# Eight 64x32 tiles in the attention loop, PSUM bank pairs as ring, plain fp32 FFN in half tiles

**Profiler page.** One profiled execution on the slowest core, in us unless ns is written; L12 is line 12 of the kernel. 1 busy time (PEld: TensorE's weight loads), 2 busy tenths in 40 slices (PEclk: granted clock), 3 DMA queues, 4 the chain that ended last, 5 costly groups with the idle time before them and its releaser, 6 DMA issues.

```text
span 145.4 us, 2926 instructions; the slowest of 8 cores (141.6 to 145.4 us)
## 1 busy us (share of the span) xinstructions
PE 127.3 (88%) x1134; PEld 59.2 (41%) x1134; DVE 105.9 (73%) x157; ACT 96.2 (66%) x145; POOL 66.4 (46%) x105
## 2 busy tenths in 40 slices
PE   5927689877996899899999989989999899999992
PEld 2316637555754525225322323322223223224991
DVE  5257926907996986787689989989989885462562
ACT  4032760539835685985989888988988989995000
POOL 8100000788809947954990961922996902000000
PEclk9999758999999999999999999999999999999999
DMA  3799993550087950000001001001201000011102
GB/s 71 108 324 322 308 343 111 194 159 7 5 284 184 258 216 5 0 24 14 5 0 36 0 5 36 0 0 41 72 0 41 0 19 19 5 47 48 36 18 72
DMA packets 9741, 12.49 MB, mean 86 GB/s; under 512 B 1136, under 2 KB 7040, under 8 KB 9472
## 3 DMA queue, kind: packets, MB, share of 16 engines
q1 hardware_dynamic: 9296, 11.84, 26.4%
q10 hardware_dynamic: 432, 0.47, 1.4%
HBM read 9.41 MB, written 2.89 MB: 85 GB/s over the span
## 4 chain that ended last, share of the span: by engine, by line
PE 53%; ACT 16%; DVE 8%; issue 7%; DMA 7%; POOL 6%; ACTq 1%; SPq 1%; POOLq 0%; DVEq 0%
PE psum L955 17%; ACT probs L587 10%; PE psum L904 9%; PE psum L928 9%; DMA res<-x 7%; PE psum L940 7%; PE psum L978 5%; DVE unit_max L733 3%; ACT q_stack L579 3%; PE psum L819 3%; PE psum L797 2%; DVE stats L624 1%; PE psum L962 1%; ACT L525 1%; POOL w_gu_low L409 1%
## 5 line engine op out<-in xcount | busy, mean ns | idle before, releaser
L733 DVE TENSOR_REDUCE unit_max<-psum 128x2 f32<-128x1024 f32 (+1 forms) x75 | 76.3, 1062 | 11.1 <-PE psum L904 10.7
L587 ACT ACTIVATE probs<-psum 128x1024 f32<-128x1024 f32 (+1 forms) x73 | 64.2, 922 | 7.2 <-PE psum L928 6.4
L955 PE MATMUL psum<-probs,v_aug 128*32 128x256 f32 x512 | 40.7, 391 | 0.5 <-ACT probs L587 0.3
L904 PE MATMUL psum<-k_stack,q_stack 51*128 51x512 bf16 x128 | 29.5, 380 | 4.7 <-ACT probs L587 3.5
L928 PE MATMUL psum<-q_stack,k_stack 51*128 51x512 bf16 x128 | 25.2, 386 | 0.2
L955 PEld LDWEIGHTS psum<-probs,v_aug 128*32 128x32 f32 x512 | 10.1, 108 | 18.1 <-issue 14.2
L928 PEld LDWEIGHTS psum<-q_stack,k_stack 51*128 51x128 bf16 x128 | 6.3, 92 | 25.5 <-issue 14.4
L904 PEld LDWEIGHTS psum<-k_stack,q_stack 51*128 51x128 bf16 x128 | 8.8, 94 | 15.8 <-ACT probs L587 11.8
L425 POOL CAST neg_parts<-neg_max 128x8 bf16<-128x8 f32 x8 | 1.7, 218 | 28.7 <-DVE neg_max L740 28.7
L409 POOL TENSOR_TENSOR w_gu_low<-gu,w_gu_high 128x512 fp32r<-128x512 f32 x8 | 10.0, 1283 | 0.6 <-ACT w_gu_high L558 0.6
L383 POOL TENSOR_TENSOR rt<-rt,rs 128x16 f32<-128x16 f32 x1 | 0.3, 315 | 21.8 <-DVE rs L705 21.8
(11 more groups left out here) (100 smaller groups left out, 152.7 us busy)
## 6 DMA issues: line engine op xcount, KB each, us to landing
gu<-wgu SPq DMA_DIRECT2D x10, 256.0 KB, 9.8
w_dn<-wdn SPq DMA_DIRECT2D x1, 1280.0 KB, 6.0
res<-x SPq DMA_DIRECT2D x4, 256.0 KB, 9.0
xn<-weights_by_expert SPq DMA_DIRECT2D x1, 1024.0 KB, 5.6
heads_out<-heads SPq DMA_DIRECT2D x8, 128.0 KB, 1.7
q_stack<-q_stacks SPq DMA_DIRECT2D x6, 96.0 KB, 4.3
k_stack<-k_stacks SPq DMA_DIRECT2D x12, 48.0 KB, 3.5
spread_all<-spread SPq DMA_DIRECT2D x1, 384.5 KB, 8.8
```

The costliest lines, as they stand in the source:

```text
L587: act.activation(probs[:, i % PSLOTS, part * BLK:(part + n) * BLK], psum[:, bank:bank + n, :].rearrange("p b n -> p (b n)"), ACT.Exp, scal ...
L733: nc.vector.tensor_reduce(unit_max[:, g % 2, a * OT + qt, part:part + n, kh], psum[:, bank:bank + n, :], AX.X, ALU.max).then_inc(max_done, 1)
L904: last = nc.tensor.matmul(pb((PLACE["max", m] + e) % RING), q_stack[rows, p, t, a, qt * P:(qt + 1) * P], k_stack[rows, p, kh * BLK:(kh + 1 ...
L955: last = nc.tensor.matmul(pb(COLLECT)[h * VW:(h + 1) * VW, 0:OWN], v_aug[:, v // 2 * 2 + e, kt, :], probs[:, i % PSLOTS, h * OWN:(h + 1) * ...
```

**Timings so far.**

| | before |
|---|---|
| device time, median | 148.07 us (147.98 to 148.17) |
| profiled execution | 147.61 us, span 145.4 us |
| TensorE matmuls busy | 127.3 us, 88% |
| VectorE busy | 105.9 us, 73% |
| ScalarE busy | 96.2 us, 66% |
| GpSimd busy | 66.4 us, 46% |

**Task.**

```python
    x = L0_attn_x
    xn = _layernorm(x, axis=-1)
    x = x + _L0_attn_ref(xn, L0_attn_Wq, L0_attn_Wk, L0_attn_Wv, L0_attn_Wo) + _L0_ffn_ref(xn, L0_ffn_router_w, L0_ffn_shared_gate, L0_ffn_shared_up, L0_ffn_shared_down, L0_ffn_w_gate, L0_ffn_w_up, L0_ffn_w_down)
    return x
```

**Change tried.** The loop's matmuls (maxima, scores, values) are cut so that each uses a tile of 64 rows by 32 columns of the array. The ring holds three pairs of banks, every job takes a pair, and banks 6 and 7 collect two halves of the weighed values, which GpSimd adds. All ten gate and up tiles are plain fp32 in the job list, a gate or an up half at a time; so is the down projection, and all splitting for fp32r is gone. K is rotated and split in PSUM, the second halves of Q and K for the first pair are spread after the first maxima, and the router's work comes after them. The rows of maxima are turned in one accumulation together with the old stack, so that one copy of 128 partitions replaces two of 3. The loads are reordered and x is laid out by chunk.

```diff
-LEAD = 12
-RING = 7
-COLLECT = RING
-
-LOGIT_BANK, Q_BANK, V_BANK, K_BANK = 0, 1, 6, COLLECT
+LEAD = 13
+SLOTS = 3
+COLLECT = [2 * SLOTS, 2 * SLOTS + 1]
+COLS = 32
+
 TURN_BANK = [2, 3, 4, 5]
-Q_SPREAD = [2, 3, 4, 5]
-K_SPREAD = [0, 1, 6, 7]
-PLAIN = 2
-PLAIN_BANK = [1, 2]
+Q_BANK, K_BANK, V_BANK = 1, [COLLECT[1], COLLECT[0]], [0, 1]
+Q_SPREAD, K_SPREAD = [2, 3], [4, 5]
+FIRST_SLOT = 1
 PSLOTS = 6
 LAG = 2
 TURN_AT = KT - 2
...
+        if m == 1:
+            jobs.append(("k_rest", 0))
+        if m == 3:
+            jobs.append(("q_rest", 0))
+        if m == UNITS + 2:
             jobs.append(("turn", 0))
-        if m == 2:
-            jobs.append(("comb", 0))
-        if m % 2 == 1 and ffn < FT:
-            jobs.append(("ffn", ffn))
-            ffn += 1
+        if m >= 1:
+            jobs.append(halves.pop(0))
     for i in range(STEPS + LAG):
         if i < STEPS:
             jobs.append(("score", i))
+        if i % 3 == 2 and halves:
+            jobs.append(halves.pop(0))
         if i % KT == TURN_AT and i // KT + 1 < KV:
             jobs.append(("turn", i // KT + 1))
         if LEAD + i < MAXIMA:
             jobs.append(("max", LEAD + i))
         if i >= LAG:
             jobs.append(("values", i - LAG))
-        if i % KT == KT // 2 and ffn < FT:
-            jobs.append(("ffn", ffn))
-            ffn += 1
+        if i % 3 == 1 and halves:
+            jobs.append(halves.pop(0))
+        if i == KT:
+            jobs.append(("comb", 0))
     return jobs + [("out", t) for t in range(OT)]
 
 
 JOBS = build_jobs()
-WIDTH = {"max": 2, "score": 2, "values": 0, "turn": 1, "ffn": 1, "out": 1, "comb": 1}
+TAKES_SLOT = ("max", "score", "turn", "gate", "out", "comb", "k_rest", "q_rest")
 OWNER, PLACE = [], {}
 for job in JOBS:
-    PLACE[job] = len(OWNER)
-    OWNER += [job] * WIDTH[job[0]]
-
-
...
+def banks(kind, n):
+
+    first = 2 * ((PLACE[kind, n] + FIRST_SLOT) % SLOTS)
+    return first, first + 1
 
 
...
+        def free_slot(kind, n):
+
+            place = PLACE[kind, n]
+            if place >= SLOTS:
+                owner, last = OWNER[place - SLOTS]
+                nc.tensor.wait_ge({"max": max_done, "score": score_done, "turn": rows_kept, "gate": gu_kept,
+                                   "comb": comb_kept, "k_rest": k1_kept, "q_rest": q1_kept}[owner], last + 1)
+            elif banks(kind, n)[0] in V_BANK:
+                nc.tensor.wait_ge(v_kept, len(V_BANK))
 
...
             for c in range(CHUNKS):
-                sp.dma_start(res[:, c * CT:(c + 1) * CT, :], x[:, c * CT:(c + 1) * CT, :]).then_inc(x_in[c], 16)
+                sp.dma_start(res[:, c * CT:(c + 1) * CT, :], x[c]).then_inc(x_in[c], 16)
+                if c == 0:
+                    sp.dma_start(ident[:, :], tables[:, 0:P]).then_inc(ident_in, 16)
+            sp.dma_start(w_qk[:, :, :], wqk).then_inc(w_qk_in, 16)
+            sp.dma_start(w_vr[:, :, :], wvr).then_inc(w_vr_in, 16)
             at = P + EXP * EXP
             sp.dma_start(rot_q[:, :, :], tables[:, at:at + 2 * OWN].rearrange("p (c s) -> p c s", c=2)
                          ).then_inc(rot_q_in, 16)
             sp.dma_start(rot_k[:, :, :], tables[:, at + 2 * OWN:].rearrange("p (c s) -> p c s", c=2)
                          ).then_inc(rot_k_in, 16)
-            sp.dma_start(w_gu(0), wgu[:, 0, :, :, :]).then_inc(w_gu_in[0], 16)
             sp.dma_start(spread_all[:, :], spread).then_inc(spread_in, 16)
+            for m in range(FT):
+                sp.dma_start(w_gu(m), wgu[:, m, :, :, :]).then_inc(w_gu_in[m], 16)
             sp.dma_start(earlier[:, :], tables[:, P:at]).then_inc(earlier_in, 16)
-            for m in range(1, FT):
-                sp.dma_start(w_gu(m), wgu[:, m, :, :, :]).then_inc(w_gu_in[m], 16)
 
...
+            def add_halves(g):
+
+                pool.wait_ge(pv_read, g + 1)
+                if g >= 2:
+                    pool.wait_ge(heads_sent[g - 2], 16)
+                pool.tensor_tensor(heads[:, g % 2, :], head_halves[:, g % 2, 0, :], head_halves[:, g % 2, 1, :], ALU.add
+                                   ).then_inc(heads_ready, 1)
...
-                            hidden(m)
-                    elif g in (1, 2):
-                        for m in range(4 * g - 2, 4 * g + 2):
-                            hidden(m)
-                    elif g == 3:
+                        router()
+                    for m in range(kept, min(FT, (2, 5, 8, FT)[min(g, 3)])):
+                        hidden(m)
+                        kept = m + 1
+                    if g == 4:
                         weigh_experts()
-                    elif g == 4:
-                        split_down(0, FT // 2)
-                    elif g == 5:
-                        split_down(FT // 2, FT)
-                        split_hidden(0, FT // 2)
-                    elif g == 6:
...
+            def k_first(half):
+                act.wait_ge(rope_sum, 2 + half)
+                act.activation(parts[:, 1, 0, half * CW:(half + 1) * CW], pb(K_BANK[half])[:, 0:CW], ACT.Copy).then_inc(part1, 1)
+
+            def k_second(half):
+                act.wait_ge(k_rest1, 1 + half)
+                act.activation(parts[:, 1, 1, half * CW:(half + 1) * CW], pb(K_BANK[half])[:, 0:CW], ACT.Copy).then_inc(part2, 1)
+
...
                 act.wait_ge(rows_ready, g + 1)
-                bank = pb(pieces(("turn", g))[0][0])
-                for t in range(2):
-                    act.activation(q_stack[t * SH:t * SH + MR, g // 2, g % 2, :, :].rearrange("m a s -> m (a s)"),
-                                   bank[t * SH:t * SH + MR, :], ACT.Copy).then_inc(rows_kept, 1)
+                act.activation(q_stack[:, g // 2, g % 2, :, :].rearrange("m a s -> m (a s)"), pb(banks("turn", g)[0]), ACT.Copy
+                               ).then_inc(rows_kept, 1)
 
...
             def exponentials(i):
                 act.wait_ge(score_ready, i + 1)
                 if i >= PSLOTS:
                     act.wait_ge(pv_done, i - PSLOTS + 1)
-                for bank, n, part in pieces(("score", i)):
-                    act.activation(probs[:, i % PSLOTS, part * BLK:(part + n) * BLK],
-                                   psum[:, bank:bank + n, :].rearrange("p b n -> p (b n)"), ACT.Exp, scale=SCALE
-                                   ).then_inc(score_done, 1)
+                first, last = banks("score", i)
+                act.activation(probs[:, i % PSLOTS, :], psum[:, first:last + 1, :].rearrange("p b n -> p (b n)"), ACT.Exp,
+                               scale=SCALE).then_inc(score_done, 1)
 
...
                 low, high = slice(0, BLK // 2), slice(BLK // 2, BLK)
                 for w, to in ((0, rope_a), (1, rope_b)):
-                    nc.vector.tensor_tensor(to[:, r, :].rearrange("p (h s) -> p h s", h=2),
-                                            bank.rearrange("p (h s) -> p h s", h=2),
-                                            rotation[:, w, :].unsqueeze(1).to_broadcast((P, 2, BLK // 2)), ALU.mult
+                    nc.vector.tensor_tensor(to[:, 0, :].rearrange("p (h s) -> p h s", h=2),
+                                            pb(Q_BANK).rearrange("p (h s) -> p h s", h=2),
+                                            rot_q[:, w, :].unsqueeze(1).to_broadcast((P, 2, BLK // 2)), ALU.mult
                                             ).then_inc(qk_read, 1)
...
+            def rope_k():
+
+                dve.wait_ge(rot_k_in, 16)
+                dve.wait_ge(k_ready, 1)
+                turned_k = psum[:, K_BANK[1]:K_BANK[0] + 1, 0:CW]
+                nc.vector.tensor_tensor(rope_b[:, 1, :].rearrange("p (h s) -> p h s", h=2), turned_k,
+                                        rot_k[:, 1, :].unsqueeze(1).to_broadcast((P, 2, CW)), ALU.mult).then_inc(qk_read, 1)
+                nc.vector.tensor_tensor(turned_k, turned_k,
+                                        rot_k[:, 0, :].unsqueeze(1).to_broadcast((P, 2, CW)), ALU.mult).then_inc(qk_read, 1)
+                dve.wait_ge(qk_read, 4)
+                for half, op in ((0, ALU.subtract), (1, ALU.add)):
+                    own = pb(K_BANK[half])[:, 0:CW]
+                    nc.vector.tensor_tensor(own, own, rope_b[:, 1, half * CW:(half + 1) * CW], op).then_inc(rope_sum, 1)
+
...
-                    nc.vector.tensor_reduce(unit_max[:, g % 2, a * OT + qt, part:part + n, kh],
-                                            psum[:, bank:bank + n, :], AX.X, ALU.max).then_inc(max_done, 1)
+                first, last = banks("max", m)
+                nc.vector.tensor_reduce(unit_max[:, g % 2, a * OT + qt, :, kh], psum[:, first:last + 1, :], AX.X, ALU.max
+                                        ).then_inc(max_done, 1)
                 if u == UNITS - 1:
 
-                    dve.wait_ge(max_done, reads("max", (g + 1) * UNITS - 1))
+                    dve.wait_ge(max_done, (g + 1) * UNITS)
                     if g >= 2:
                         dve.wait_ge(neg_split, g - 1)
```

(146 more changed lines are left out.)

332 lines of the change are left out of this document (147 added, 185 removed).

**After the run.** Run time went up by 6.2%.

The changed kernel is slower: it takes 156.2 to 157.2 us against 146.4 to 148.4 us of the kernel before, a ratio of 1.0615 with a 95% interval of 1.0539 to 1.0692. (The median of all its 11 runs is 162.3 us, because in more than half of them the cores of one die were disturbed and the time was up to 13 us longer; such runs are left out here.) The profiled execution took 156.55 us; its slowest core has a span of 154.7 us.

What follows compares the result with a forecast made beforehand. The prediction took TensorE and VectorE as nearly level in the steady part, between a start, a lead and a tail. Its terms, -6 + 3.5 + 3 - 2.5 - 2 + 2 = -2 us, gave 145.6 us, range 141 to 150.5.

Steps and rivals of the forecast that it cites:

- the lead: From the first maximum to the first exponential: about 20 us instead of 16.6, plus 3.5, with six plain FFN tiles.
- The start: Until the first maximum, 33.3 us before: less spreading first, plain FFN tile and router later; 6 us off.
- The four tiles left in the first steps: The four FFN tiles left after the first exponential lie in the first twelve steps instead of two: plus 3 us.
- Steady heads: Heads in the steady part: from 10.6 us to about 10.1 each; five heads give 2.5 us back.
- One copy instead of two when the maxima are turned, and cheaper early steps: One copy per turn of the maxima and cheaper early steps give about 2 us more back.
- The tail: After the last values: the down projection of a token tile goes from 3.85 to 4.9 us, twice, plus 2 us.
- The way to the other side: Steady heads: three slots and over twice the matmuls and loads keep 10.6 us or more; 151 us; slower by over 2%: 0.19.

**Why the prediction was wrong.**

The prediction was 145.6 us, about 2 us faster, with a range of 141 to 150.5; measured were 156.2 to 157.2 us against 148 us. The times below are means over the eight cores of the profiled executions unless a core is named. Heads are numbered from 0, "the first reduction" is VectorE's first one over a unit of row maxima, and a tile is one of the ten gate and up tiles of the FFN.

The main cause of the slower time lies in the gate and up tiles between the first reduction and head 2's final maximum: 33.8 us before, 48.3 us after, 14.5 us lost against 8.6 us gained ahead of it. On core 0, with 3.4 us of low clock, the stretch took 46.7 us instead of 33.3 us. TensorE is busy there with gate and up for 22.2 us instead of 11.8 us: nine tiles instead of seven, now in plain fp32 halves of 1.10 and 1.07 us at full clock instead of three fp32r products of 1.6 us together. It also stands 5.0 us instead of 0.3 us until ScalarE has copied a tile: in the ring of three bank pairs each tile inherits the pair of the tile before, so ScalarE's 0.88 us of tanh and copy come onto TensorE's path. Three experiments give parts of it back. With the same products as whole tiles, each after two units of maxima, the stretch took 44.3 us and the kernel 152.9 us. With these whole tiles as three fp32r products it took 42.5 us. With half tiles, but three of the six tiles of the lead in another buffer, it took 46.0 us. A second cause, instructions that reach TensorE late in head 3, is told below; with whole tiles and the down weights loaded early the kernel took 148.7 to 148.9 us, so these two changes together undo nearly all of the slowdown.

Step by step:

- **The start, forecast 6 us shorter.** Right and too small: the first reduction came 8.6 us earlier, 22.9 instead of 31.5 us.
- **The lead, forecast 20 us instead of 16.6 us.** This is the step that failed. From TensorE's first maximum to the first exponential it took 27.5 us instead of 16.5 us, 11.0 us more and not 3.5. I summed TensorE's work (2 us for a plain tile, the maxima, two spreads, gaps between shapes), put the wait for a bank pair at nothing and took the ring for something that matters only in the steady heads. On core 0 (25.9 us) TensorE stood 3.7 us there for ScalarE's copy, against 0.3 us before. A tile with its two maxima took 3.55 us, of which 1.0 us is the time until the pair is free, where it took at most 2.5 us before. The six products took 14.8 instead of 10.1 us, twice the forecast's 2.4 us more, the first of them at 1.2 GHz.
- **The four tiles left in the first steps, forecast 3 us more.** Mis-sized as well: from the first exponential to the first one of head 2 it took 30.1 instead of 24.5 us, 5.6 us more. The choice of the plain product, which the forecast had as its reason, is a small part: with three fp32r products put back in whole tiles, first reduction to head 2 got 1.8 us shorter.
- **The clock, no term.** In the kernel before no core is at 1.2 GHz between its first maximum and 48 us. After, the granted clock is 0.50 to 0.63 between 24 and 28 us on all cores, and two stay at 0.50 until 41 us, among plain fp32 tiles; those two were the slowest, 154.3 and 154.7 us against 149.3 to 152.7, and needed 51.9 us for the stretch of which core 0 needed 46.7. Idle matmuls in the waits shortened the longest low stretch from 17 to 10 us and made the kernel no faster (157.2 to 159.8 us), as the gap from head 3 to head 4 grew in the same run.
- **Steady heads, forecast from 10.6 to 10.1 us.** Right: 10.05 us. I had put it down to tiles of one shape and to unbroken reductions. With scores and maxima in 64x128 tiles, and the reductions still unbroken, a head took 10.60 us; so it is the tiles. The forecast counted five such heads; it came in three, -1.5 instead of -2.5 us.
- **A new wait in head 3, no term.** From head 3 to head 4 the mean core took 12.0 us instead of 10.5, up to 13.8, because TensorE's instructions came late while 1280 KB of down weights and other loads filled the DMA engines. In the kernel with whole tiles TensorE stood 2.96 us in the middle of a group of matmuls on one core, with one 16 KB packet of instructions landing in that time; the early load of these weights took the gap to 10.05 us and the time from 152.9 to 148.9 us. In the changed kernel itself it also took the gap to 10.05 us, but the time fell by less than 1 us: its slowest cores, those with the long low clock, had lost only 1.0 us in that gap.
- **One copy instead of two when the maxima are turned, and cheaper early steps, forecast 2 us shorter.** Not seen: head 2 to 3 took 0.4 us more, and the time from head 7's final maximum to the last exponential grew by 0.3 us.
- **The tail, forecast 2 us longer.** Right in kind: the down projection took 4.5 and 4.3 us for the two token tiles instead of 3.8 and 3.6, and the time from the last exponential to the end grew by 1.5 us.
- **The way to the other side** was given as a steady head of 10.6 us or more, through the ring of three pairs and the number of instructions, 151 us. Both things cost, but elsewhere: the ring ahead of the steady heads, the instructions in one place, through their fetch.

What stays open: the kernel with whole tiles and fp32r products still needs 42.5 us between the first reduction and head 2, against 33.8 us. Two more tiles of 1.6 us there make an estimated 3.3 us of these 8.7; what the two spreads moved behind the first maximum, the wait that is left and the low clock add was read from traces and not taken apart by a run. With half of the gate and up work left out, which was to price the work, seven of eight cores stayed at 1.2 GHz until 57 us and the time did not change, so it priced nothing.

**What to carry to other kernels.**

When jobs of different kinds share a ring of buffers, write down for each job which job owned its buffer before and how long that owner keeps it after TensorE is done; if a kind always inherits from itself, its consumer's time is added to every turn (here 0.88 us a tile). In this chain whole tiles lost 4 us less than halves with other work between them. Count also which work a new order puts behind the point from which the critical path runs: here it was two tiles more. When tiles multiply the instructions of a loop, keep large loads out of that loop, and look for an engine that stands in the middle of a group of matmuls that has no wait in it. Compare the stretches core by core, since the slowest core may differ from run to run for a reason of its own.

**What the runs showed of the hardware.**

- With whole tiles TensorE stood up to 2.96 us within eight matmuls with no semaphore between them, at 80.4 us, with the DMA engines 74 to 100% busy from 76 to 82 us, and one 16 KB instruction packet fell into that time. It came with 19 instruction packets per execution and, with the loads at the same place, not with 13, and went away on all eight cores when 1280 KB were loaded earlier.
- With half of the gate and up matmuls left out the kernel took as long as with all (155.9 to 157.3 us): seven of eight cores were granted 1.2 GHz from 24 to 57 us, while matmuls covered 3.3 to 3.6 us of each 4 us shown; with all of the work six of eight had 2.4 GHz back by 30 us. The Trainium skill, "TensorE: Matmul & The Clock Gate", section "Part 1: The HAM clock gate (the "warmup" mystery)", says that the low clock is the default state and that activity releases it; the two runs agree in direction, as the one with less work was low for longer.
- Matmuls of scores, maxima and values in one tile shape of 64x32 took 10.05 us per head, with 64x128 for two of the three kinds 10.60 us, though a step then has 20 matmuls instead of 32.
